# Moving the convolution's edge addition from VectorE to GpSimd, ahead of the shift of the h2 rows

**Profiler page.** One profiled execution on the slowest core, in us unless ns is written; L12 is line 12 of the kernel. 1 busy time (PEld: TensorE's weight loads), 2 busy tenths in 40 slices (PEclk: granted clock), 3 DMA queues, 4 the chain that ended last, 5 costly groups with the idle time before them and its releaser, 6 DMA issues. The chain is left out here.

```text
span 946.6 us, 24337 instructions
## 1 busy us (share of the span) xinstructions
PE 829.0 (88%) x6272; PEld 626.6 (66%) x6273; DVE 726.8 (77%) x2252; ACT 406.2 (43%) x721; POOL 533.6 (56%) x418
## 2 busy tenths in 40 slices
PE   4699998989899898999730799999999999999995
PEld 2355555556555554565520689989999999999994
DVE  3678988999999999989855457777777777777673
ACT  3166655766566567655410223232333333333231
POOL 1023467767677677666554156555555555555555
PEclk9699999999999999999755799999999999999998
DMA  5511365656666656535568467777777777777675
GB/s 157 143 62 64 82 196 179 169 159 136 185 168 174 178 195 143 168 130 164 150 194 307 111 121 145 137 137 142 147 140 138 135 138 136 146 143 138 134 126 69
DMA packets 108462, 139.22 MB, mean 147 GB/s; under 512 B 10240, under 2 KB 93440, under 8 KB 108432
## 3 DMA queue, kind: packets, MB, share of 16 engines
q0 software_dynamic: 30688, 52.45, 26.2%
q1 hardware_dynamic: 55040, 57.02, 25.0%
q10 hardware_dynamic: 22704, 29.41, 10.0%
HBM read 72.15 MB, written 66.69 MB: 147 GB/s over the span
## 5 line engine op out<-in xcount | busy, mean ns | idle before, releaser
L1349 POOL DMA_INDIRECT out_x<-arena x142 | 229.5, 1616 | 199.7 <-DMA out_x<-arena 88.4
L643 POOL DMA_INDIRECT sorted_x<-arena x128 | 131.9, 1030 | 44.6 <-issue 43.8
L1491 PE MATMUL bank<-WEH,arena 128*128 x568 | 154.8, 273 | 1.7 <-DVE arena L1433 1.7
L1475 PE MATMUL bank<-arena,WEH 128*128 128x256 f16 x568 | 155.7, 274 | 0.0
L1476 PE MATMUL bank<-arena,WEH 128*128 128x256 f16 x568 | 155.7, 274 | 0.0
L1477 PE MATMUL bank<-arena,WEL 128*128 128x256 f16 x568 | 155.6, 274 | 0.0
L1493 PE MATMUL bank<-WEH,arena 128*128 x568 | 154.8, 273 | 0.0
L1492 PE MATMUL bank<-WEL,arena 128*128 x568 | 154.8, 273 | 0.0
L1389 ACT ACTIVATE arena<-bank 128x512 f32<-128x512 f32 x142 | 83.3, 597 | 115.7 <-PE bank L1477 97.6
L1379 ACT ACTIVATE arena<-bank 128x512 f16<-128x512 f32 x71 | 42.4, 597 | 188.9 <-PE bank L1462 188.9
L1181 PE MATMUL bank<-arena,WFL 128*128 128x512 f16 x256 | 98.6, 385 | 0.0
(11 more groups left out here) (202 smaller groups left out, 1831.1 us busy)
## 6 DMA issues: line engine op xcount, KB each, us to landing
arena<-sorted_x ACTq DMA_DIRECT2D x71, 260.0 KB
arena<-sorted_x SPq DMA_DIRECT2D x71, 256.0 KB
X<-in_x SPq DMA_DIRECT2D x16, 512.0 KB, 12.4
arena<-in_w ACTq DMA_DIRECT2D x16, 512.0 KB, 4.3
out_x<-X SPq DMA_DIRECT2D x16, 512.0 KB, 4.3
arena<-mod_rows SPq DMA_DIRECT2D x16, 512.0 KB, 11.3
arena<-mod_rows SPq DMA_DIRECT2D x16, 256.0 KB, 3.4
sorted_x<-arena SPq DMA_DIRECT2D x5, 516.0 KB, 6.1
```

The lines of the kernel that those rows point to most:

```text
L643: pool.indirect_dma_start(sorted_x, bass.IndirectOffsetOnAxis(ap=slots_b[s][:, i:i + 1], axis=0), buffer[:, i % J], None).then_inc(scatter ...
L1349: pool.indirect_dma_start(out, bass.IndirectOffsetOnAxis(ap=index[s][:, t:t + 1], axis=0), yo[s][:, t], None, compute_op=ALU.add).then_inc ...
L1475: nc.tensor.matmul(dst, WEH[:, cols], xh[s][:, m], start=m == 0, stop=False)
L1491: nc.tensor.matmul(dst, gh[r][:, f, tok], WEH[:, cols], start=f == 0, stop=False)
```

**Old kernel.**

| what | value |
|---|---|
| median of three runs | 953.5 us |
| time of the profiled execution | 948.44 us |
| its span in the trace | 946.6 us |
| busy: TensorE, VectorE, ScalarE, GpSimd | 88%, 77%, 43%, 56% |
| granted TensorE clock, mean | 0.938 |
| edge addition on VectorE (line 968), 16 times | min 154, median 167, max 2360 ns |
| first and last start of that addition | 42.4 and 440.1 us |
| GpSimd's 128x4 TENSOR_SCALAR of line 608, mean | 265 ns |
| GpSimd's shift (line 685) and residual (line 692), mean | 2354 and 2358 ns |

**Computes.**

```python
def causal_depthwise_conv(x, w):
    B, T, D = x.shape
    K = w.shape[1]                                  # 4 taps
    xp = jnp.pad(x, ((0, 0), (K - 1, 0), (0, 0)))
    out = jnp.zeros_like(x)
    for k in range(K):
        out = out + xp[:, k:k + T, :] * w[:, k]
    return out
...
i_raw = causal_depthwise_conv(jnp.einsum('bth,hd->btd', x, Wi), conv_i)
f_raw = causal_depthwise_conv(jnp.einsum('bth,hd->btd', x, Wf), conv_f)
forget_gate = jax.nn.sigmoid(f_raw)
i = jax.nn.silu(i_raw) * (1.0 - forget_gate)
# h = f_t * h + i_t over the tokens, RMS norm, gate silu(g_raw), Wo
...
h = _layernorm(x) * (1 + cb) + sb                   # the h2 rows, input of the experts
```

**Patch.** GpSimd makes the addition of `edge`, after it has waited for both of ScalarE's evacuations and ahead of its own wait for the scaled h2 rows. It signals a semaphore of its own, on which VectorE's first tap of each half waits. The counts of `conv_ok` shrink by the one signal that VectorE no longer gives.

```diff
-        CONV = M * (TAPS - 1) + 1
+        CONV = M * (TAPS - 1)
         TAPPED = [CONV - 1, CONV]
-        conv_ok = count("conv_ok", CONV)
+        conv_ok, edged = count("conv_ok", CONV), count("edged", 1)
...
                     if has(d):
                         scatter_begin(h2[s], range(0, 1))
+                    if has(a):
+                        evac.wait(pool, a, M)
+                        nc.gpsimd.tensor_tensor(y[:, :, 0:TAPS - 1], y[:, :, 0:TAPS - 1],
+                                                flat4(edge[:, :, bass.ds(a, 1), :]), ALU.add).then_inc(edged.sem, 1)
                     if has(c):
                         scaled2.wait(pool, c)
...
-                    def edges():
-
-                        evac.wait(dve, a, M)
-                        nc.vector.tensor_tensor(y[:, :, 0:TAPS - 1], y[:, :, 0:TAPS - 1],
-                                                flat4(edge[:, :, bass.ds(a, 1), :]), ALU.add).then_inc(conv_ok.sem, 1)
-
                     def tap(k, m):
 
-                        conv_ok.wait(dve, a, 1 if k == 1 else 1 + (k - 2) * M + m + 1)
+                        if k == 1:
+                            edged.wait(dve, a)
+                        else:
+                            conv_ok.wait(dve, a, (k - 2) * M + m + 1)
...
                     if has(a):
-                        edges()
                         for k, m in ((1, 0), (1, 1), (2, 0), (2, 1), (3, 0)):
                             tap(k, m)
```

**Outcome.** About level: a run takes 0.44% less time than it did.

The changed kernel takes 948.69 us (median of 20 runs, 943.55 to 952.94) against 953.08 us for the kernel before (20 runs on the same chip, 947.8 to 956.44). The ratio is 0.9956, with a 95% interval of 0.9939 to 0.9973: 4.2 us faster by the ratio, 0.44%.

The account below looks back on a forecast made before the run. It took VectorE, nearly without slack, to bound the mixer and TensorE the unchanged expert stage. Five held batches give 10 us, eleven free ones cost 1, some 3 are taken back: about 6 us gained, 947.5 us, range 941 to 953.5.

Parts of the forecast that it names:

- VectorE has nearly no slack in the mixer: Mixer: VectorE's few idle microseconds are only waits of 0.2 to 2 us, and GpSimd waits 11.9 us for its moments.
- About four of twelve batches, five of sixteen, are held: VectorE's edge addition beside GpSimd's shift: held for 2.35 us against 0.167 free, in about that many batches.
- A held batch's first tap comes 2.0 us earlier: VectorE's first tap after the edge: starts at about 250.6 in place of 252.64 in the batch shown.
- The taps aren't held in turn: VectorE's five taps read PSUM, so they shouldn't be held beside GpSimd's work; 3.37 us for five beside the residual.
- Free batches cost 0.1 us each: Eleven batches without a hold: VectorE sheds 0.17 us, may wait up to 0.3 us for the edge; 1 us in all.
- the strongest way to a slower kernel: GpSimd's edge held behind VectorE's scaling in every batch, GpSimd's loop sets the pace: 958.5 us; slower given 0.08.
- GpSimd's longer chain and the waits of the scaling take back 3 us: Mixer: GpSimd's added work and line 926's waits, which grow when VectorE is early, return some 3 us of the gain.
- the likeliest class: Whole kernel: faster by over 0.5%, given a chance of 0.58.

**Why the prediction was right, with a gain set too high.**

**The main cause.** VectorE's edge addition was held for the whole length of GpSimd's shift, 2.35 us in place of 0.16, in five of sixteen batches of the traced execution (those at 195.85, 250.26, 304.25, 358.97 and 440.09 us in the trace before). The change ends that: no first tap waits for the shift any more. With the order of before and only the small table moved to PSUM, no addition took over 163 ns, and the kernel gained 0.35% (ratio 0.9965, interval 0.9940 to 0.9989), like the change's 0.44%. With the edge on GpSimd but behind the shift, the first tap came 2.7 us late in all fourteen batches that have a shift, and the kernel took 1.9% longer than before. So the gain is the end of the hold, not the move of work to GpSimd.

The Trainium skill, "SBUF — State Buffer", section "Who interferes with whom", says that a VectorE instruction with two SBUF inputs contends with a GpSimd instruction that reads SBUF, and that the port pair they share is an exclusive lock. The traces agree: held beside the 2.34 us shift the six-element addition took 2.34 us, and with one input in PSUM 160 ns.

**Step by step.**

- *VectorE has nearly no slack in the mixer.* Too strong. Five holds of 2.19 us (2.35 less 0.16) bought 4.2 us when they ended, 0.84 us each; with the edge behind the shift, fourteen delays of 2.7 us cost some 22 us over the changed kernel, 1.6 each. By these totals 1.1 to 1.4 us of lateness in a batch stay hidden (an estimate).
- *About four of twelve batches, five of sixteen, are held.* Right: the trace shows those five, four of them in the stretch that was counted.
- *A held batch's first tap comes 2.0 us earlier.* Right: in the batch at 250 us it starts 0.42 us after the evacuation in place of 2.50, so 2.1 us.
- *The taps aren't held in turn.* Right: 3.38 us for five beside the shift, 3.37 before.
- *Free batches cost 0.1 us each.* Right in the mean. From 100 to 440 us VectorE waited 3.5 us for the edge, up to 0.5 us in eight of thirteen batches: 0.27 us in the mean of the thirteen, less the 0.17 that VectorE sheds. The edge takes 198 ns, less than the 265 assumed; in four batches it was itself held behind VectorE's scaling and took 0.42 to 0.82 us. A hold of this kind in every batch, the strongest way to a slower kernel, did not come.
- *GpSimd's longer chain and the waits of the scaling take back 3 us.* This is the term that missed. Five holds of 2.19 us are 11 us; the free batches took about 1 and 4.2 came through, so about 6 went here, where 3 had been set down. The scaling's waits alone grew by 4.5 us (6.4 to 10.9) in twelve batches. Behind them stands ScalarE, which may normalise new h2 rows only when the scatters out of that buffer have landed: it waited 70.4 us for that, 62.4 before. From the end of the last scatter's issue on GpSimd to the start of normalising there passed 4.51 us before and 5.30 us after, in the mean of twelve batches of the timelines. So the longer wait lies behind the issue, in the landing: 0.8 us more in each batch.

That VectorE was no longer the pace after the change was shown by relief: without one more tap, 0.7 us less in every batch, the ratio to the kernel before stayed at 0.9958 (0.9956 for the change). With 1.7 us less work on GpSimd ahead of its last two scatters (most of a subtraction left out) it went to 0.9899, and with both to 0.9906. So part of the 11 us had been slack, and GpSimd's side came next. That it is the loop through GpSimd's scatters, their landing and ScalarE's normalising is read from the waits; no run singled it out. With the last two scatters issued ahead of that subtraction, ScalarE's wait for landings fell from 70.4 to 26.2 us and the kernel took 950.43 us against 950.03 for the one before; but there VectorE's products beside the subtraction took 20.6 us more, so that run doesn't settle it.

Hence 6 us were forecast and 4.2 measured; the range held the time of 948.69 us, and the likeliest class, over 0.5% faster, was just missed by the measured 0.44%, whose interval (0.27 to 0.61%) holds 0.5%.

What stays open is what sets the landing. When GpSimd issued its last scatters 1.7 us earlier, because the subtraction ahead of them was cut short, the gap from issue to normalising grew from 5.3 to 6.5 us (mean of twelve batches), so most of the lead was lost there. In the changed kernel's trace the last load of x is issued at 363.3 us, and the three gaps from 409 us on are 3.2 to 4.1 us, against 4.0 to 7.4 earlier. That points to other transfers beside the scatters, but no run took them away.

**What to carry to other kernels.**

A tiny VectorE instruction that lasts as long as a GpSimd instruction beside it (here 2.34 us against 0.16 alone) is a sign of a hold; look for a minimum and a maximum that lie far apart in one group. Here it was freed in two ways that gained the same within the intervals: by giving it to the other engine ahead of the long instruction (ratio 0.9956), or, with no new work for GpSimd, by keeping one of its inputs in PSUM (0.9965). Before counting a freed wait as gain, look at what the next instruction on that engine waits for: here GpSimd's side was close behind, and under half of the freed time came through (4.2 of 11 us).

**What the hardware showed beyond that.**

The hold works both ways: VectorE held GpSimd as well. In the changed kernel GpSimd's edge of 0.20 us, started 0.46 us into VectorE's scaling, took 0.82 us and ended only behind it (timelines of VectorE and GpSimd):

```profile
303.58 1.22 DVE L930 TENSOR_TENSOR arena<-arena 128x1024 f32<-128x1024 f32 x1
...
304.04 0.82 POOL L683 TENSOR_TENSOR arena<-arena,edge 128x6 f32<-128x6 f32 x1
```

And moving GpSimd's 2.14 us subtraction a few microseconds later, beside VectorE's products, made those 1470 ns long in the mean in place of 681, and the gain of the change was gone in that kernel. The taps, with one input in PSUM, ran beside GpSimd's shift and residual at full speed: none took over 752 ns in any of the traces, with a median of 739 or 740.
